# The second layer's running attention: the queries' root mean square computed ahead of the values', the query weight folded into the group mask, all four row groups of a batch scored in one run, and two layer norms by square root

**Profile.** How to read it: one execution, slowest core, us unless ns; L and a number is a source line. 1 busy time by engine, 2 the same in 40 slices (tenths; PEclk the granted TensorE clock), 3 DMA queues, 4 the chain that set the end, 5 groups by cost and what they waited for, 6 DMA issues and landing times.

```text
span 704.2 us, 20217 instructions
## 1 busy us (share of the span) xinstructions
PE 650.7 (92%) x7752; PEld 446.2 (63%) x7752; DVE 491.1 (70%) x1370; ACT 396.5 (56%) x1432; POOL 126.9 (18%) x185
## 2 busy tenths in 40 slices
PE   4799999999889999879998899999999999978997
PEld 4577777777667776559984355555555555544597
DVE  5678787878865746652226889888988988156474
ACT  2888888888845421444441266666666666712261
POOL 5222422424332101300002011111111110002000
PEclk9999999999999999989999999999999999999999
DMA  6200020110513303036647006555564550120000
GB/s 188 60 25 3 15 64 0 44 35 10 177 75 42 39 1 113 8 87 142 123 67 178 2 2 92 68 146 81 65 158 64 75 107 2 36 86 1 1 2 16
DMA packets 39392, 44.03 MB, mean 63 GB/s; under 512 B 7819, under 2 KB 33302, under 8 KB 37014
## 3 DMA queue, kind: packets, MB, share of 16 engines
q1 hardware_dynamic: 39318, 43.02, 29.0%
HBM read 25.71 MB, written 0.26 MB: 37 GB/s over the span
## 4 chain that ended last, share of the span: by engine, by line
PE 63%; DVE 15%; ACT 12%; issue 7%; POOL 2%; DMA 1%; DVEq 0%; POOLq 0%; ACTq 0%; SPq 0%
PE banks L1702 57%; ACT sb_home L881 9%; PE banks L1705 6%; DVE sb_arena L1178 3%; DVE sb_xn L1117 1%; POOL sb_rstd L702 1%; DVE sb_arena L1275 1%; DVE sb_kw L1187 1%; DVE sb_stats L1104 1%; DVE sb_qss L1257 1%; DVE sb_xn L1482 1%; DMA sb_w<-in_L_xattn_w_in 1%; DVE sb_home L1233 1%; ACT sb_kw L902 1%; POOL sb_arena L495 1%
## 5 line engine op out<-in xcount | busy, mean ns | idle before, releaser
L1035 ACT ACTIVATE sb_w<-banks 128x1024 f32<-128x1024 f32 x128 | 131.1, 1024 | 81.2 <-PE banks L1702 80.8
L881 ACT ACTIVATE sb_home<-banks 128x128 f32<-128x128 f32 x512 | 134.6, 335 | 12.1 <-PE banks L1702 8.6
L881 ACT ACTIVATION_READ_ACCUMULATOR sb_home<-banks 128x1 f32 x512 | 125.4, 268 | 0.0
L1702 PE MATMUL banks<-sb_kp 128*128 128x512 f32 x392 | 104.8, 410 | 5.8 <-DVE sb_kp L1223 3.1
L1702 PE MATMUL banks<-sb_arena 128*32 128x256 f32 (+5 forms) x2192 | 98.7, 305 | 11.1 <-DVE sb_arena L1178 7.1
L1482 DVE CUSTOM_DVE_ANT_0 sb_arena<-banks,sb_home 128x512 f32<-128x512 f32 x128 | 88.4, 690 | 22.6 <-PE banks L1702 22.4
L1702 PEld LDWEIGHTS banks<-sb_arena 128*32 128x32 f32 (+2 forms) x2192 | 71.9, 115 | 41.3 <-DVE sb_arena L1178 11.2
L1482 DVE CUSTOM_DVE_ANT_0 sb_xn<-banks,sb_home 128x512 f32<-128x512 f32 x128 | 87.8, 686 | 0.0
L1702 PEld LDWEIGHTS banks<-sb_kp 128*128 128x128 f32 x392 | 70.9, 191 | 25.6 <-ACT sb_msq L884 3.9
L1702 PE MATMUL banks<-sb_w,sb_home 128*9 128x128 f32 x2048 | 80.4, 275 | 0.6 <-ACT sb_w L1035 0.6
L1178 DVE TENSOR_TENSOR sb_arena<-sb_arena,sb_kw 128x1024 f32<-128x1024 f32 x64 | 75.5, 1221 | 1.9 <-DVE sb_kw L1187 0.7
(11 more groups left out here) (344 smaller groups left out, 962.1 us busy)
## 6 DMA issues: line engine op xcount, KB each, us to landing
sb_kp<-sb_ctxT_hi SPq DMA_DIRECT2D x64, 128.0 KB, 4.3
sb_ctxT_hi<-in_ctx SPq DMA_DIRECT2D x16, 256.0 KB, 4.1
sb_arena<-in_ctx SPq DMA_DIRECT2D x16, 256.0 KB, 5.4
sb_w<-in_L_ffn_w SPq DMA_DIRECT2D x16, 256.0 KB, 4.2
sb_kp<-sb_ctxT_lo SPq DMA_DIRECT2D x32, 128.0 KB, 4.5
sb_home<-in_L_ffn_w SPq DMA_DIRECT2D x8, 512.0 KB, 5.8
sb_home<-in_mask_Bx1xSxS_ik SPq DMA_DIRECT2D x2, 1024.0 KB, 9.3
sb_ctxT_lo<-in_mask_Bx1xSxS_ik SPq DMA_DIRECT2D x1, 1024.0 KB, 5.0
```

The costliest lines, as they stand in the source:

```text
L881: act.activation(sq[:, j % 2, h * D:(h + 1) * D], PS[:, 1 + 2 * (j % 2) + h // 4, h % 4 * D:(h % 4 + 1) * D], ACT.Square, accum_out=ss[:, ...
L1035: act.activation(pexp[:, t % 2, :], PS[:, 2 * (t % 2):2 * (t % 2) + 2, :] .rearrange("p a n -> p (a n)"), ACT.Exp, scale=float(D) ** -0.5) \
L1702: return pe.matmul(dst, lhsT, rhs, start=start, stop=stop, skip_group_check=True)
```

**Timings so far.**

- time, median of 3 runs (lowest to highest): 705.87 us (705.59 to 706.07)
- the profiled execution: own time, span of its trace: 705.88 us, 704.2 us
- mean granted TensorE clock over the span: 0.985
- busy share: PE, DVE, ACT, POOL: 92%, 70%, 56%, 18%
- chain of work that ended last: PE, DVE, ACT, issue, POOL: 63%, 15%, 12%, 7%, 2%
- ln4 norm, projections, squares, transposed queries: about 620 to 634.4 us of the span
- scores, products and sums of the running attention: about 634.4 to 651.6 us
- ln5 norm, router, sorting of rows by expert: about 651.6 to 664 us
- experts: about 664 to 704 us

**Computes.**

```python
def rms_norm_multihead(x, weight):
    normed = x32 * rsqrt(mean(x32 * x32, axis=-1, keepdims=True) + 1e-8)
    return normed * weight                      # weight: (heads, head width)

def _L1_attn_ref(X, Wq, Wv, q_norm_w, v_norm_w):
    K = X.reshape(B, L, H, d)
    Q = rms_norm_multihead((X @ Wq.T).reshape(B, L, H, d), q_norm_w)
    V = rms_norm_multihead((X @ Wv.T).reshape(B, L, H, d), v_norm_w)
    W = cumsum(einsum('blhd,blhe->blhde', K, V), axis=1)
    return einsum('blhd,blhde->blhe', Q, W).reshape(B, L, D)
...
x = x + _L1_xattn_ref(ctx, ctx, _layernorm(x), mask, W_fc, b_fc)
x = x + _L1_attn_ref(_layernorm(x), Wq, Wv, q_norm_w, v_norm_w)    # the change is here
x = x + _L1_ffn_ref(_layernorm(x), router_w, router_b, w1, w2)     # one expert of 8 for each row
```

**Change tried.**

- The mean square, root and reciprocal of the queries are computed by themselves, the values' after them; before, one pass served both.
- The queries' weight is no longer multiplied into the rows on VectorE; it is loaded as a column and multiplied into `ownmask`. The values' weight is multiplied in by GpSimd.
- The scores of batch b are issued as four matmuls one after the other, one for each row group, ahead of the products of batch b-1; before, they were issued in pairs, with three pairs ahead.
- The rstd of ln4 and ln5 is a square root on ScalarE and a reciprocal on VectorE; before, a power on GpSimd.
- The exponential's table is asked for after ln5's root. The counts of unread matmuls change (14 to 17, 0 to 3, 20 to 11, 0 to 7; 14 to 12, 0 to 3, 9 to 7).

```diff
+        sd = sb("sd", [P, B])
...
-            for n, name in ((QW, "L1_attn_q_norm_w"), (VW, "L1_attn_v_norm_w")):
+            for n, name in ((VW, "L1_attn_v_norm_w"),):
...
+                sp.dma_start(bcol[:, 2:3], T["L1_attn_q_norm_w"].rearrange("h (d a) -> (h d) a", a=1)) \
+                    .then_inc(mark("w_all"), 16)
... GpSimd
-            rstd_of("ln4")
-
             pool.wait_ge(*at("q1_T"))
-            for b in range(1, B):
+            head_blocks(pool, 1).then_inc(mark("qbd"), 1)
+            pool.wait_ge(*at("rms_v0"))
+            pool.tensor_tensor(v1r[:, :, :], v1r[:, :, :], bc(rows[:, VW:VW + 1, :], [P, B, D]), ALU.mult) \
+                .then_inc(mark("rms_v"), 1)
+            for b in range(2, B):
                 head_blocks(pool, b).then_inc(mark("qbd"), 1)
...
-            rstd_of("ln5")
... ScalarE
+            def root_of(name):
+
+                act.wait_ge(*at(name + "_var"))
+                act.activation(sd[:, :], vpe[:, :], ACT.Sqrt).then_inc(mark(name + "_sd"), 1)
...
+            root_of("ln4")
             copy(xT1[:, :], PS[:, 0, :], "ln4_T_ps", 1, "ln4_T")
             for bank, name, dst in ((1, "rms_q_ps", t1r), (2, "rms_v_ps", v1r)):
                 act.wait_ge(*at(name))
                 act.activation(dst[:, :, :].rearrange("p b d -> p (b d)"), PS[:, bank, :], ACT.Square) \
                     .then_inc(mark("rms_sq"), 1)
-            act.wait_ge(*at("rms_ms"))
-            act.activation(q_rms[:, :], q_ms[:, :], ACT.Sqrt).then_inc(mark("rms_sd"), 1)
...
+            rms_root("q", 0)
             copy(qT1[:, :], PS[:, 3, :], "q1_T_ps", 1, "q1_T")
-            act.activation(warm[:, 1:2], ones[:, 0:1], ACT.Exp)
+            rms_root("v", 1)
...
+            root_of("ln5")
+            act.activation(warm[:, 1:2], ones[:, 0:1], ACT.Exp)
... VectorE
+                if name + "_sd" in once:
+                    dve.wait_ge(*at(name + "_sd"))
+                    ch(dve.reciprocal(rstd[:, :], sd[:, :]))
...
+            ch(dve.tensor_scalar(ownmask[:, :], ownmask[:, :], bcol[:, 2:3], None, ALU.mult))
...
-            for n, (name, dst, wrow) in enumerate((("rms_q", q1r, QW), ("rms_v", v1r, VW))):
-                ch(dve.tensor_tensor(..., PS[:, 1 + n, :]..., bc(q_rms[...]...), ALU.mult))
-                dve.tensor_tensor(dst[:, :, :], dst[:, :, :], bc(rows[:, wrow:wrow + 1, :], [P, B, D]),
-                                  ALU.mult).then_inc(mark(name), 1)
...
+            mean_squares("q", 0, t1r)
+            over_rms("q", 0, q1r, "rms_q")
+            mean_squares("v", 1, v1r)
             dve.wait_ge(*at("q1_T"))
             head_blocks(dve, 0).then_inc(mark("qbd0"), 1)
+            over_rms("v", 1, v1r, "rms_v0")
... TensorE
-            keep_busy(14, 7)
+            keep_busy(17, 7)
             turn_rows(xn, 0, "ln4", "ln4_T_ps")
+            keep_busy(3, 7)
             pe.wait_ge(*at("ln4_T"))
...
-            keep_busy(20, 7)
+            keep_busy(11, 7)
             turn_rows(q1r, 3, "rms_q", "q1_T_ps")
-            pe.wait_ge(*at("q1_T"))
-            pe.wait_ge(*at("rms_v"))
+            keep_busy(7, 0)
...
+            def causal_scores(b):
+
+                pe.wait_ge(*(at("qbd", b) if b >= 1 else at("qbd0")))
+                if b >= 1:
+                    pe.wait_ge(*at("s1", 2 * b - 1))
+                for g in range(G):
                     r = slice(g * HG * HD, (g + 1) * HG * HD)
+                    ins = mm(PS[:, causal_banks(2 * b + g // 2) + g % 2, :], xT1[r, b * S:(b + 1) * S], qbd[r, b, :])
+                    if g % 2 == 1:
+                        ins.then_inc(mark("s1_ps"), 1)
...
-            for i in range(3):
-                causal_scores(i)
+            causal_scores(0)
             for b in range(B):
                 if b + 1 < B:
-                    causal_scores(2 * b + 3)
+                    causal_scores(b + 1)
                 causal_rows(b)
-                if b + 2 < B:
-                    causal_scores(2 * b + 4)
                 causal_turn(b)
-            keep_busy(14, 7)
+            keep_busy(12, 7)
             turn_rows(xn, 0, "ln5", "ln5_T_ps")
+            keep_busy(3, 7)
             pe.wait_ge(*at("ln5_T"))
             route("r1", rw1[:, :])
-            keep_busy(9, 7)
+            keep_busy(7, 7)
             pe.wait_ge(*at("r1_oh"))
```

More of the change, by code:

```diff
@@ L25 @@
         "consts", "kp_const", "ln0_rstd", "ln0b_rstd", "wp_rstd", "ln1_rstd", "ln2_rstd", "qpack_0",
-        "ln3_rstd", "tables", "ln4_rstd", "ln5_rstd",
+        "ln3_rstd", "tables", "rms_v",
     ],
@@ L29 @@
         "w_hi", "xq_T", "q_norm", "cov_norm", "decorr", "wp_exp", "gauss", "ln1_T", "sc_exp", "pT", "oT",
-        "ln2_T", "x2_hi", "r0_exp", "xo_T", "ln4_T", "rms_sd", "q1_T", "x5_hi", "ln5_T", "r1_exp", "xg",
+        "ln2_T", "x2_hi", "r0_exp", "xo_T", "ln4_sd", "ln4_T", "rms_sdq",
+        "q1_T", "rms_sdv", "ln5_sd", "x5_hi", "ln5_T", "r1_exp", "xg",
     ],
@@ L164, in perceiver_two_layers @@
         wbar = sb("wbar", [P, H])
-        G_, B_, BOUT, BV, BO, BFC, QW, VW, WPB1, WPG, WPB, NB = range(12)
+        G_, B_, BOUT, BV, BO, BFC, VW, WPB1, WPG, WPB, NB = range(11)
         rows = sb("rows", [P, NB, P])
@@ L168, in perceiver_two_layers @@
         rb1 = sb("rb1", [P, E])
-        bcol = sb("bcol", [P, 2])
+        bcol = sb("bcol", [P, 3])
         xs = sb("xs", [P, B, D])
@@ L541, in _ @@
             sp.dma_start(rb1[:, :], row_of("L1_ffn_router_b").to_broadcast([P, E])).then_inc(mark("w_all"), 16)
-            with nc.allow_non_contiguous_dma(reason="two bias vectors, one element a partition"):
+            with nc.allow_non_contiguous_dma(reason="three vectors, one element a partition"):
                 for n, name in enumerate(("L0_attn_bq", "L0_attn_bk")):
@@ L1052, in _, with rms_root @@
                     .then_inc(mark("rms_sq"), 1)
-            act.wait_ge(*at("rms_ms"))
-            act.activation(q_rms[:, :], q_ms[:, :], ACT.Sqrt).then_inc(mark("rms_sd"), 1)
+            def rms_root(part, n):
+                act.wait_ge(*at("rms_ms" + part))
+                act.activation(q_rms[:, n * B * NH:(n + 1) * B * NH], q_ms[:, n * B * NH:(n + 1) * B * NH], ACT.Sqrt) \
+                    .then_inc(mark("rms_sd" + part), 1)
+            rms_root("q", 0)
             copy(qT1[:, :], PS[:, 3, :], "q1_T_ps", 1, "q1_T")
-            act.activation(warm[:, 1:2], ones[:, 0:1], ACT.Exp)
+            rms_root("v", 1)
             def causal_copy(b):
@@ L1114, in layer_norm @@
                     beside()
-                dve.wait_ge(*at(name + "_rstd"))
+                if name + "_sd" in once:
+                    dve.wait_ge(*at(name + "_sd"))
+                    ch(dve.reciprocal(rstd[:, :], sd[:, :]))
+                else:
+                    dve.wait_ge(*at(name + "_rstd"))
                 for b in range(B):
@@ L1544, in _, with mean_squares @@
             layer_norm(xs, xn, "ln4")
-            for n, src in enumerate((t1r, v1r)):
+            def mean_squares(part, n, src):
+                half = q_ms[:, n * B * NH:(n + 1) * B * NH]
                 dve.wait_ge(*at("rms_sq", n + 1))
[L1547 to L1554, removed]
-            for n, (name, dst, wrow) in enumerate((("rms_q", q1r, QW), ("rms_v", v1r, VW))):
[L1556 to L1559, removed]
-                dve.tensor_tensor(dst[:, :, :], dst[:, :, :], bc(rows[:, wrow:wrow + 1, :], [P, B, D]),
-                                  ALU.mult).then_inc(mark(name), 1)
+                ch(dve.tensor_reduce(out=half, in_=src[:, :, :].rearrange("p b (h d) -> p (b h) d", d=HD),
+                                     axis=AX.X, op=ALU.add))
@@ new lines, in mean_squares, with over_rms @@
+                dve.tensor_scalar(half, half, 1.0 / HD, RMS_EPS, ALU.mult, ALU.add) \
+                    .then_inc(mark("rms_ms" + part), 1)
+            def over_rms(part, n, dst, done):
+                half = q_rms[:, n * B * NH:(n + 1) * B * NH]
+                dve.wait_ge(*at("rms_sd" + part))
+                ch(dve.reciprocal(half, half))
+                dve.tensor_tensor(dst[:, :, :].rearrange("p b (h d) -> p (b h) d", d=HD),
+                                  PS[:, 1 + n, :].rearrange("p (h d) -> p h d", d=HD),
+                                  bc(half.unsqueeze(2), [P, B * NH, HD]), ALU.mult).then_inc(mark(done), 1)
@@ L1799, in _ @@
             phase_a(pe, step)
-            pe.wait_ge(*at("w_all", 16 * 16))
+            pe.wait_ge(*at("w_all", 16 * 17))
             for k in range(2, 7):
@@ L2223, in _ @@
                 ins.then_inc(mark(name), 1)
-            keep_busy(20, 7)
+            keep_busy(11, 7)
             turn_rows(q1r, 3, "rms_q", "q1_T_ps")
-            pe.wait_ge(*at("q1_T"))
-            pe.wait_ge(*at("rms_v"))
[L2229 to L2237, removed]
+            keep_busy(7, 0)
[4 more added lines that the diff above has]
+                for g in range(G):
                     r = slice(g * HG * HD, (g + 1) * HG * HD)
```

(7 more changed lines are left out.)

**Outcome.** Change in run time: -0.7%.

| | before | changed |
|---|---|---|
| time, median (lowest to highest), 5 executions each | 706.07 us (705.59 to 717.66) | 700.91 us (700.62 to 701.78) |
| ratio to before, 95% interval | | 0.993 (0.9914 to 0.9946) |
| the profiled execution: own time, span | 705.88 us, 704.2 us | 700.62 us, 698.9 us |
| mean granted TensorE clock of the span | 0.985 | 0.988 |

The kernel is 5.16 us faster by the medians. The execution of 717.66 us was disturbed; such ones are left out of every ratio and of the medians of before that follow, and without it the difference is 5.06 us.

A forecast was written before the change was run, and what follows sets the result against it. From ln4 to the experts one serial chain, with no engine full, was taken to set the end. The terms 3.1 + 0.2 + 0.5 + 0.9 = 4.7 us, and a little more for the clock, gave 701.1 us, range 699.6 to 703.4.

The forecast's parts named there:

- What bounds this stretch: From ln4 to the experts: one serial chain sets the end and no engine is full there.
- The two norms, 0.5 us each: ln4 and ln5: root and reciprocal at 0.5 us replace GpSimd's 1.01 us power, saving 0.5 us at each.
- The queries' transpose 2.6 us earlier beside ln4's share: Queries' path: transpose at 630.0 us instead of 633.09, 3.1 us earlier, 0.5 of them ln4's.
- a gain from nine unread matmuls fewer: Ahead of the queries' transpose: twenty unread matmuls held it past the ready queries; nine of them leave the path.
- the values' square hold the queries' root on ScalarE: Queries' path: the values' square still stands before the queries' root on ScalarE, so not all is won.
- The loop over batches, 0.2 us: Loop over batches: scores, products, copy and transpose follow strictly, about 3.6 us a batch as before; gain 0.2 us.
- the first half: Scores in the loop: four row groups in one run take about 1.2 us instead of 2.26.
- The router, 0.9 us: Router: seven unread matmuls instead of nine give back 0.9 us at the lower clock, 2.1 at the full clock.
- A little more for a clock that may hold better: TensorE's clock: fewer gaps may hold it better, a little more gain on top of the summed 4.7 us.
- The strongest way to the other side: Loop: row groups not side by side, 1.1 us exposed scores in three batches, lower clock; 707.5 us; chance of slower 0.03.

**Why the prediction was right in the sum and wrong in two of its terms.**

The forecast was 701.1 us with a range of 699.6 to 703.4; the changed kernel took 700.91 us against 706.07, the ratio 0.993 with an interval of 0.9914 to 0.9946. The main cause of the measured outcome is that three serial stretches between the second layer's cross attention and its experts, in which one engine waits for another, lost work: the queries' path (about 2.0 us at the full TensorE clock), two layer norms (1.3 us together), and two unread matmuls that stood in the way of the router's sorting (an estimated 0.4 us). The order of the scores gave about 0.3 us. Together that is 4.0 us; the remaining 1 us or so is TensorE's clock, by subtraction. The two terms that missed are the router's and the queries' path.

**What bounds this stretch: right.** It was said that from ln4 to the experts no engine is full and one chain sets the end. The two traces differ by 7.05 us between the end of the cross attention and the sorting, and by 0.03 us behind it: what was taken out of the chain, work and clock together, came out of the time.

**The two norms, 0.5 us each: right, somewhat too small.** A power on GpSimd of 1.01 us gave way to a root of 0.21 and a reciprocal of 0.18 us. Each norm lost 0.65 us in the traces. With the power put back alone the kernel took 702.22 us, 1.31 more.

**The queries' transpose 2.6 us earlier beside ln4's share: right in direction, wrong in size and in two of its waits.** The path from the projections to the transpose went from 7.86 to 4.47 us, by 3.39. At the full clock the old path takes 6.50 us, shown twice: in the kernel before with only the unread matmuls changed, and in the changed kernel with the old path put back. So the shorter path is worth 2.03 us, and with it put back alone the kernel took 702.48 us, 1.57 more. The other 1.36 us of the two traces is clock: the old trace stood at 0.55 and 0.59 there. It delayed the values' square by 0.85 us and stretched twenty unread matmuls from 4.48 to 5.33 us, so that they ran past the queries. By the rows at the full clock the 2.03 us are about 0.8 for the values' mean square, 0.7 for the product by the weights, 0.4 for a reciprocal of 64 instead of 128 columns (0.55 against 0.95), and 0.1 for smaller operations. The forecast named these three and added a gain from nine unread matmuls fewer; at the full clock the twenty ended 0.08 us before the queries were ready, so that part was the clock. It also let the values' square hold the queries' root on ScalarE; in the changed kernel that square ended at 629.05 us, and the root started at 629.21 behind VectorE's mean square, so it held nothing.

**The loop over batches, 0.2 us: right.** A run of four row groups takes 1.14 us, as one of two groups took 1.13, but scores, products, copy and transpose follow each other. A batch in the middle took 3.44 us from one run of scores to the next, where the forecast had 3.6 and products followed each other by 3.69 before. The loop lost 0.25 us; with the scores issued in pairs again the kernel took 701.37 us, 0.46 more, which its executions do not tell apart from nothing. On the first half, the Trainium skill, "TensorE: Matmul & The Clock Gate", section "Part 3: Packing small matmuls — row/col tiling", says that matmuls in different row groups of the array run at the same time. By that, the trace agrees: 1.14 us for four against 1.13 for two.

**The router, 0.9 us: wrong.** The step that failed is "seven instead of nine give back 0.9 us": it kept the lower clock, though the sentence behind it named 2.1 us for the full one. The stretch from the router's product to the start of the sorting went from 4.63 to 2.52 us, by 2.11. Seven unread matmuls took 1.67 us, 0.24 each, instead of 0.42. By that the two that were left out are worth 0.48 us at most; I estimate 0.4 us for the count, and the rest is the clock; no run had nine of them at the full clock.

**"A little more for a clock that may hold better": right in sign, and the largest thing I did not work out.** The pieces in the traces sum to 7.05 us where I had 4.7. That the total came out near the forecast is in part luck: the changed kernel's trace stood at a lower clock, 0.62 and 0.81, from 204 to 210 us, in a stage that the change does not touch, and that and smaller shifts cost 1.78 us. Such stretches come and go from execution to execution. The same kernel before had spans with a mean clock of 0.981 to 0.990 and times of 703.20 to 708.79 us in 35 executions. At an equal mean clock of 0.988 it took 704.86 us in the median of 8, and the changed kernel 700.62 and 701.15 us in two: about 4.0 us less, and the work removed sums to the same: 1.3 + 2.03 + 0.25 + the estimated 0.4. So the work was worth less than the 4.7 us forecast, and the clock made up the rest. The remaining 1 us or so of the medians would then be low stretches that were fewer; that is a subtraction, not a run of its own. On this, the Trainium skill, "TensorE: Matmul & The Clock Gate", section "What's actually happening", says that a monitor of TensorE's recent activity sets its clock gate and does not start afresh with the kernel. The spread of the unchanged kernel is compatible with that.

**The strongest way to the other side: not what came, but real.** I had named thinner work of TensorE in the loop that draws the lower clock into it. The changed kernel's loop ran at 1.00. With the added unread matmuls left out it ran at 0.50 for most of two batches, the loop took 20.96 instead of 16.95 us, and the kernel 704.97 us: 4.06 us of the 5.16 were gone. With only the seven unread matmuls just ahead of the loop left out the kernel took 703.39 us. In the kernel before the same counts of unread matmuls alone, with seven instead of nine at the router, gave about 1.2 us (704.53 against 705.71 us, not told apart from none by the interval), and 0.3 to 0.5 us at an equal mean clock. So these unread matmuls are not a gain by themselves so much as the condition for the shorter chain to count. Why the same gap ahead of the loop did no harm in the kernel before was not tested; its pairs of scores kept TensorE busier, 13.90 of 16.60 us against 10.44 of 14.87.

The steps do not add up one by one. Put back or left out alone in the changed kernel they cost 1.31 us (the norms), 1.57 (the queries' path), 0.46 (the order of the scores) and 4.06 (the added unread matmuls), 7.4 us in all, against 4.8 us between the medians of all executions (705.71 and 700.91). The last is no work of its own: it is the lower clock that the shorter chain met in the loop without them. The medians come from separate comparisons, between which that of the unchanged kernel moved by up to 1.2 us, so the single steps are better read from the traces.

**What to carry to other kernels.**

In a serial stretch, take the work that only a side branch needs (here the values' mean squares and the values' weight) off the path of the branch that TensorE waits for, and fold a factor of the branch itself (the queries' weight) into an operand that is multiplied in anyway. Count unread matmuls against the arrival of what comes behind them, at both clock levels: too many stand in the way, too few let the clock fall in a later stage, where it costs more. When two traces are compared, read the granted clock of each stretch first, also of stretches that the change does not touch, and compare times at an equal clock before work is credited with a difference.

**What the runs showed of the hardware that was not expected.**

- Work taken out ahead of a stage can cost there through the clock: without the added unread matmuls the projections and the router stayed at 1.00, and the loop behind them fell to 0.50 for about 10 us, after TensorE had been busy for 0.94 us of 632 to 634 and 0.59 us of 634 to 636 (2.00 and 0.59 us with them in place). A run of scores then took 2.09 instead of 1.14 us.
- With the norms by power the trace stood at the lower clock in the cross attention's last product (2.07 us instead of 1.16), and with the old queries' path too (1.69 us); the other six traces have 1.16 us there. The low stretches stand in other places in other executions; one trace of each kernel does not tell how far the change has a part in that.
- A root on 128x4 elements takes 0.21 us on ScalarE and a reciprocal 0.18 us on VectorE, where a power on GpSimd takes 1.01 us; a reciprocal of 128x64 takes 0.55 us and one of 128x128 0.95 us.
